# The first unit's u3 product moved ahead of the adjacency, and the loop turned to match

### What is the reference?

```python
h = x                                  # x: (16, 512, 256) fp32, adj: (512, 512)
for _ in range(3):
    a = einsum('nm,bmd->bnd', adj, h)  # in_mat and out_mat are both adj
    av = concatenate([a, a], -1)
    z = sigmoid(av @ w3.T + b3 + h @ u3.T + c3)
    r = sigmoid(av @ w4.T + b4 + h @ u3.T + c3)
    hv = tanh(av @ w5.T + b5 + (r * h) @ u5.T + c5)
    h = (1 - z) * h + z * hv
return layernorm(x + h)                # over the last axis
```

### What does the change do?

The loads of x and u3 are issued ahead of the adjacency. TensorE transposes x and u3 first, into banks 6 and 7 (x) and 4 (u3), and computes the u3 product of the first unit between the second and the third adjacency tile. The copy of x into `hT` moves from VectorE to ScalarE. In the loop, the u3 product of the next pair's first unit now ends an iteration instead of beginning one, ahead of the two waits that end it.

```diff
--- before.py
+++ after.py
@@ -167,9 +167,11 @@
         banks = [ctx.enter_context(nc.psum_tensor(f"bank{i}", [P, N], F32)) for i in range(8)]
 
         u_bank, ra_bank, z_bank, v_bank = banks[0:2], banks[2:4], banks[4:6], banks[6:8]
-        PREP = [("adj", 0, 4), ("adj", 1, 5), ("adj", 2, 6), ("adj", 3, 7),
-                ("u3", 0, 4), ("w4", 0, 5), ("w3", 0, 6), ("w5", 0, 7), ("u5", 0, 2)]
-        SPLIT = {what: q + 1 for q, (what, i, bank) in enumerate(PREP)}
+        PREP = [("u3", 0, 4), ("adj", 0, 5), ("adj", 1, 6), ("adj", 2, 7), ("adj", 3, 4),
+                ("w4", 0, 5), ("w3", 0, 6), ("w5", 0, 7), ("u5", 0, 4)]
+        FIRST_ADJ = 1
+        FIRST_REST = FIRST_ADJ + NT
+        x_bank = banks[6:8]
 
 
         x_loaded = [sem(f"x_loaded{s}") for s in range(SLOTS)]
@@ -290,10 +292,11 @@
 
             adj_rows = adj.rearrange("(t p) m -> p t m", p=P)
             columns = N // HALVES
+            sp.dma_start(x_in[0][:, :, :], x_rows[0]).then_inc(x_loaded[0], 16)
+            sp.dma_start(w_in["u3"][:, :, :], u3_w.rearrange("(t p) i -> p t i", p=P)).then_inc(w_loaded["u3"], 16)
             sp.dma_start(adj_in[:, :, 0:columns], adj_rows[:, :, 0:columns]).then_inc(adj_loaded[0], 16)
-            sp.dma_start(x_in[0][:, :, :], x_rows[0]).then_inc(x_loaded[0], 16)
             sp.dma_start(adj_in[:, :, columns:N], adj_rows[:, :, columns:N]).then_inc(adj_loaded[1], 16)
-            for w, src in (("u3", u3_w), ("w4", w4_w), ("w3", w3_w), ("w5", w5_w), ("u5", u5_w)):
+            for w, src in (("w4", w4_w), ("w3", w3_w), ("w5", w5_w), ("u5", u5_w)):
                 sp.dma_start(w_in[w][:, :, :], src.rearrange("(t p) i -> p t i", p=P)).then_inc(w_loaded[w], 16)
             sp.dma_start(x_in[1][:, :, :], x_rows[1]).then_inc(x_loaded[1], 16)
             sp.dma_start(x_mixed[1][:, :, :], x_mixed_rows[1]).then_inc(x_mixed_loaded[1], 16)
@@ -428,7 +431,7 @@
                     elif j == 0 and t == 0:
                         pe.wait_ge(nat_lo_ready, half(p, k, 1))
                     if j == 0 and first:
-                        pe.wait_ge(prep_lo, t + 1)
+                        pe.wait_ge(prep_lo, FIRST_ADJ + t + 1)
                     hi, lo = (n[s][:, t * D + j * P:t * D + (j + 1) * P] for n in (nat_hi, nat_lo))
                     done = product(ra_bank[j], hi, lo, adjT_hi[:, t, :], adjT_lo[:, t, :], t == 0, t == NT - 1)
                 done.then_inc(a_done, 1)
@@ -448,38 +451,48 @@
 
             for _ in range(WARM_UPS):
                 nc.tensor.transpose(v_bank[0][:, 0:P], ident[:, :], ident[:, :])
-            for q in range(NT):
-                if q == NT // HALVES:
-
-                    pe.wait_ge(x_loaded[0], 16)
-                    for j in range(HALVES):
-                        for t in range(NT):
-                            done = nc.tensor.transpose(u_bank[j][:, t * P:(t + 1) * P],
-                                                       x_in[0][:, t, j * P:(j + 1) * P], ident[:, :])
-                        done.then_inc(x_transposed, 1)
-                pe.wait_ge(adj_loaded[q // (NT // HALVES)], 16)
-                prepare(q)
+            pe.wait_ge(x_loaded[0], 16)
+            for j in range(HALVES):
+                for t in range(NT):
+                    done = nc.tensor.transpose(x_bank[j][:, t * P:(t + 1) * P],
+                                               x_in[0][:, t, j * P:(j + 1) * P], ident[:, :])
+                done.then_inc(x_transposed, 1)
+            pe.wait_ge(w_loaded["u3"], 16)
+            prepare(0)
+
+            def gate_input(p, k):
+                s = k % SLOTS
+                pe.wait_ge(h_lo_ready, half(p, k, 1))
+                for j in range(HALVES):
+                    weigh(u_bank[j], "u3", j, hT_hi[s], hT_lo[s]).then_inc(u_done, 1)
+
+            pe.wait_ge(adj_loaded[0], 16)
+            prepare(FIRST_ADJ)
+            pe.wait_ge(first_hT_ready, 1)
+            prepare(FIRST_ADJ + 1)
+            pe.wait_ge(prep_lo, 1)
+            gate_input(0, 0)
+            pe.wait_ge(adj_loaded[1], 16)
+            pe.wait_ge(first_hT_ready, HALVES)
+            prepare(FIRST_ADJ + 2)
+            prepare(FIRST_ADJ + 3)
             for j in range(HALVES):
                 adjacency(0, 0, j, first=True)
-            for q in range(NT, len(PREP)):
+            for q in range(FIRST_REST, len(PREP)):
                 w = PREP[q][0]
                 if w in w_sum:
                     pe.wait_ge(w_added, 1 + list(w_sum).index(w))
                 else:
                     pe.wait_ge(w_loaded[w], 16)
-                if w == PREP[-1][0]:
-                    pe.wait_ge(a_lo_ready, half(0, 0, 0))
                 prepare(q)
-            pe.wait_ge(prep_lo, SPLIT["u3"])
 
             def pair(p, last):
                 for k in range(UNITS):
                     s = k % SLOTS
 
 
-                    pe.wait_ge(h_lo_ready, half(p, k, 1))
-                    for j in range(HALVES):
-                        weigh(u_bank[j], "u3", j, hT_hi[s], hT_lo[s]).then_inc(u_done, 1)
+                    if k > 0:
+                        gate_input(p, k)
 
                     pe.wait_ge(a_lo_ready, half(p, k, 1))
                     if k == 0:
@@ -511,7 +524,7 @@
                                                        hT[1][:, j, t * P:(t + 1) * P], ident[:, :])
                         done.then_inc(last_transposed, 1)
                 else:
-
+                    gate_input(p, UNITS)
                     pe.wait_ge(z_ready, half(p, UNITS - 1, 1))
                     pe.wait_ge(v_ready, half(p, UNITS - 1, 1))
 
@@ -547,18 +560,28 @@
 
             act.wait_ge(scratch_ready, 1)
             load_table()
-            for q, (what, i, bank) in enumerate(PREP):
-                if q == NT // HALVES:
-                    new_rows(0, 0)
-                if what == "u3":
-                    for j in range(HALVES):
-                        act.wait_ge(x_transposed, j + 1)
-                        nc.scalar.copy(hT_hi[0][:, j, :], u_bank[j][:, :]).then_inc(h_hi_ready, 1)
-                    a_high(0, 0, 0)
-                    a_high(0, 0, 1)
+            def prepare_high(q):
+                what, i, bank = PREP[q]
                 act.wait_ge(prep_done, q + 1)
                 dst = adjT_hi[:, i, :] if what == "adj" else flat(wT_hi[what])
                 nc.scalar.copy(dst, banks[bank][:, :]).then_inc(prep_hi, 1)
+
+            for j in range(HALVES):
+                act.wait_ge(x_transposed, j + 1)
+                nc.scalar.copy(hT_hi[0][:, j, :], x_bank[j][:, :]).then_inc(h_hi_ready, 1)
+            prepare_high(0)
+            for j in range(HALVES):
+                act.wait_ge(h_lo_ready, j + 1)
+                nc.scalar.copy(hT[0][:, j, :], x_bank[j][:, :]).then_inc(first_hT_ready, 1)
+            prepare_high(FIRST_ADJ)
+            prepare_high(FIRST_ADJ + 1)
+            new_rows(0, 0)
+            prepare_high(FIRST_ADJ + 2)
+            prepare_high(FIRST_ADJ + 3)
+            a_high(0, 0, 0)
+            a_high(0, 0, 1)
+            for q in range(FIRST_REST, len(PREP)):
+                prepare_high(q)
 
             act.wait_ge(prep_lo, len(PREP))
 
@@ -669,22 +692,22 @@
                 nc.vector.tensor_tensor(w_sum[w], w_in[w][:, :, 0:D], w_in[w][:, :, D:2 * D],
                                         ALU.add).then_inc(w_added, 1)
 
-            for q in range(NT):
-                if q == NT // HALVES:
-                    new_rows_low(0, 0)
-                prepare_low(q)
             for j in range(HALVES):
                 dve.wait_ge(h_hi_ready, half(0, 0, j))
-                nc.vector.tensor_copy(hT[0][:, j, :], u_bank[j][:, :]).then_inc(first_hT_ready, 1)
-                nc.vector.tensor_tensor(hT_lo[0][:, j, :], u_bank[j][:, :], hT_hi[0][:, j, :],
+                nc.vector.tensor_tensor(hT_lo[0][:, j, :], x_bank[j][:, :], hT_hi[0][:, j, :],
                                         ALU.subtract).then_inc(h_lo_ready, 1)
+            prepare_low(0)
+            prepare_low(FIRST_ADJ)
+            prepare_low(FIRST_ADJ + 1)
+            new_rows_low(0, 0)
+            prepare_low(FIRST_ADJ + 2)
+            prepare_low(FIRST_ADJ + 3)
             add_weight_halves("w4")
             a_low(0, 0, 0)
             add_weight_halves("w3")
             add_weight_halves("w5")
-            prepare_low(NT)
             a_low(0, 0, 1)
-            for q in range(NT + 1, len(PREP)):
+            for q in range(FIRST_REST, len(PREP)):
                 prepare_low(q)
 
             dve.wait_ge(bias_loaded, 16 * len(BIASES))
```

### Where does the old version spend its time?

How to read it: one execution, slowest core, us unless ns; L and a number is a source line. 1 busy time by engine, 2 the same in 40 slices (tenths; PEclk the granted TensorE clock), 3 DMA queues, 4 the chain that set the end, 5 groups by cost and what they waited for, 6 DMA issues and landing times.

```text
span 953.1 us, 11675 instructions
## 1 busy us (share of the span) xinstructions
PE 937.3 (98%) x4098; PEld 766.0 (80%) x4098; DVE 817.3 (86%) x1366; ACT 472.2 (50%) x794; POOL 31.0 (3%) x37
## 2 busy tenths in 40 slices
PE   8999999999999999999999999999999999999994
PEld 7888888888888888888888888888888888888883
DVE  6878799888998889978898888988889888898877
ACT  5544555455544554455445554555445544554443
POOL 1000000000000000000000000000000000000005
PEclk9999999999999999999999999999999999999997
DMA  6321232223222321233113411242113321231111
GB/s 201 87 66 45 58 75 88 67 69 80 48 88 66 103 51 44 88 88 88 44 44 99 120 46 44 46 130 89 44 44 82 116 66 44 64 92 44 45 33 56
DMA packets 67360, 68.90 MB, mean 72 GB/s; under 512 B 5264, under 2 KB 62608, under 8 KB 67344
## 3 DMA queue, kind: packets, MB, share of 16 engines
q1 hardware_dynamic: 67184, 68.70, 26.4%
q0 software_dynamic: 160, 0.01, 0.0%
HBM read 19.40 MB, written 8.39 MB: 29 GB/s over the span
## 4 chain that ended last, share of the span: by engine, by line
PE 97%; POOL 1%; DMA 1%; issue 1%; DVE 1%; ACT 0%; POOLq 0%; SPq 0%; DVEq 0%
PE bank L409 32%; PE bank L408 32%; PE bank L410 32%; DMA adj_in<-in_adj_dram 1%; PE bank L444 0%; POOL hT L399 0%; POOL x_mixed L396 0%; DVE rh_lo L850 0%; POOL rstd L384 0%; DVE y L822 0%; POOLq L101 0%; DVE bank L842 0%; ACT z_sb L602 0%; ACT r_sb L590 0%; DVE rh L846 0%
## 5 line engine op out<-in xcount | busy, mean ns | idle before, releaser
L542 ACT CAST aT_hi<-bank 128x512 fp32r<-128x512 f32 x96 | 56.5, 588 | 206.3 <-PE bank L410 206.3
L409 PE MATMUL bank<-adjT_lo,nat_hi 128*128 128x512 f32 x384 | 153.2, 399 | 0.0
L408 PE MATMUL bank<-adjT_hi,nat_hi 128*128 128x512 f32 x384 | 151.4, 394 | 0.0
L410 PE MATMUL bank<-adjT_hi,nat_lo 128*128 128x512 f32 x384 | 150.5, 392 | 0.0
L842 DVE TENSOR_TENSOR bank<-bank,u_sb 128x512 f32<-128x512 f32 x96 | 67.2, 700 | 87.7 <-PE bank L410 85.3
L570 ACT ACTIVATE v_sb<-bank,bias 128x512 f32<-128x512 f32 x96 | 66.3, 690 | 80.5 <-PE bank L410 80.5
L723 DVE STREAM_TRANSPOSE h_blocks<-hT 128x512 f32<-128x512 f32 x94 | 102.9, 1095 | 0.0
L577 ACT COPY u_sb<-bank 128x512 f32<-128x512 f32 x96 | 56.4, 588 | 76.2 <-PE bank L410 76.2
L590 ACT ACTIVATE r_sb<-bank,bias 128x512 f32<-128x512 f32 x96 | 66.2, 690 | 55.5 <-DVE bank L842 55.4
L408 PEld LDWEIGHTS bank<-adjT_hi,nat_hi 128*128 128x128 f32 x384 | 72.1, 188 | 18.3
L410 PEld LDWEIGHTS bank<-adjT_hi,nat_lo 128*128 128x128 f32 x384 | 72.1, 188 | 17.2
(11 more groups left out here) (99 smaller groups left out, 1919.1 us busy)
## 6 DMA issues: line engine op xcount, KB each, us to landing
nat<-h_blocks SPq DMA_DIRECT2D x188, 128.0 KB, 2.7
x_in<-in_x_dram SPq DMA_DIRECT2D x16, 512.0 KB, 4.2
x_res<-x_in SPq DMA_DIRECT2D x16, 512.0 KB, 3.8
x_mixed<-in_x_dram SPq DMA_DIRECT2D x15, 512.0 KB, 4.1
hT<-x_blocks SPq DMA_DIRECT2D x60, 128.0 KB, 2.8
out_dram<-y SPq DMA_DIRECT2D x15, 512.0 KB, 4.9
adj_in<-in_adj_dram SPq DMA_DIRECT2D x2, 512.0 KB, 5.0
change<-in_L_gnn_u_w_dram SPq DMA_DIRECT2D x2, 256.0 KB, 7.9
```

Of the source, the lines that this page charges most:

```text
L408: nc.tensor.matmul(bank[:, :], w_hi, m_hi, start=first, stop=False)
L409: nc.tensor.matmul(bank[:, :], w_hi, m_lo, start=False, stop=False)
L410: return nc.tensor.matmul(bank[:, :], w_lo, m_hi, start=False, stop=last)
L542: nc.scalar.copy(aT_hi[:, j, :], ra_bank[j][:, :]).then_inc(a_hi_ready, 1)
```

### What were the times without the change?

| what | value |
|---|---|
| median of 3 runs | 955.45 us (955.29 to 958.05) |
| span of the profiled execution | 953.1 us |
| TensorE (PE) busy | 937.3 us, 98% |
| VectorE (DVE) busy | 817.3 us, 86% |
| ScalarE (ACT) busy | 472.2 us, 50% |
| share of TensorE in the chain of waits that ended last | 97% |
| waits of TensorE that the profile reports | 5.4 us at the end (L510), 2.0 us before the warm-up transposes, 0.9 us for the adjacency |

### Did it help?

About level: a run takes 0.32% more time than it did.

The changed kernel took 958.60 us (median of 7 runs, 957.37 to 960.14) against 955.45 for the kernel before (median of 7, 954.64 to 958.05): ratio 1.0032, 95% interval 1.0022 to 1.0041. It is slower by 3.15 us, and the time lies in the predicted range of 955.4 to 959.8. The ratio lies just over the bound of 0.3% and its interval on both sides of it, so whether "within 0.3%", the likeliest case of the prediction, or "slower by over 0.3%" came true is not settled. The profiled execution took 957.37 us, the shortest of the seven, with a span of 955.6 us; the one before had a span of 953.1.

What follows compares the result with a forecast made beforehand. The prediction took TensorE to bound the kernel and carry start losses to the end: w4 begins at about 21.5 after 2 us of idleness, everything 1.8 us later, so 955.45 + 1.8 = 957.3 us, range 955.4 to 959.8.

Steps and rivals of the forecast that it cites:

- within 0.3%: Outcome for the whole kernel: time within 0.3% of the kernel before; chance 0.72.
- slower by over 0.3%: Outcome for the whole kernel: more than 0.3% slower than the kernel before; chance 0.25.
- TensorE carries any delay of its first products to the end, one for one: From first real product to the last at 937 us TensorE has no reported wait, so start gains or losses carry through.
- turning the loop is worth nothing: In the loop: turning it moves only two waits that nobody sees, worth about zero.
- the u3 product would start at 8.3: At the start: after casts on ScalarE from 5.7 and subtractions on VectorE from 6.3, the u3 product can start at 8.3.
- the 12.0 that I had: At the start: u3 product takes 2.8, to 11.1; eight adjacency transposes take 0.9, to 12.0, when the adjacency products follow.
- w4 would wait for the last split, for 2 us, and begin at 21.5: Ahead of w4: transposes end at 19.4, splits later with nothing covering them; TensorE idles 2 us, w4 begins at about 21.5.
- I had written 3.9: From 17.6 to w4 at about 21.5: cast of a 0.64, subtractions 0.1 + 4 x 0.6 + 0.7, and 0.15 to start.
- I had 17.6: At the start: the 24 adjacency products take 5.6 us and end at 17.6.
- The sum: Whole kernel: everything after the start is 1.8 us later, so 955.45 + 1.8 = 957.3, which is 0.2%.
- the idleness might lower TensorE's clock: At the start: 2 us of idleness, or gaps before 8.3, lower the granted clock; 3 us at half rate cost 1.6: 959.

### Why was the prediction right, and where it was short?

The main cause of the measured 3.15 us: the first u3 product no longer stands between the weights' transposes and the first w4 product, where it had hidden the splits of the weights, so TensorE now sits idle there for 2.14 us until VectorE has made the last low part. When w4 was made to wait for its own split alone, the changed kernel took 955.83 us instead of 958.60, and its ratio to the kernel before was 1.0006 (0.9997 to 1.0015). The prediction named this cause and forecast 1.8 us for it; it was too small by 1.3.

- **That TensorE carries any delay of its first products to the end, one for one.** Right. The first w4 product began 2.43 us later (22.11 against 19.68) and the span was 2.5 us longer. Over seven traces the time from that product to the end was 933.1 to 933.5 us.
- **That turning the loop is worth nothing.** Right. The kernel before with the loop alone turned took 954.93 us, ratio 0.9996 (0.9987 to 1.0005).
- **That the u3 product would start at 8.3.** Short by 0.4: it started at 8.70. The chain of casts and subtractions was right: the low part of u3 ended at 8.07. But the transposes of two adjacency tiles stood ahead of the product in TensorE's queue, and my sum had no term for them or for the landing of their data. The data landed at 7.85, and the product followed the transposes at 8.70. Another execution of the same kernel had the data at 8.19 and was later throughout by 0.3. Where the data landed at 7.63 (with w4 waiting for its own split alone), the product still began at 8.66, since there the splits of x and u3 came later and the low part of u3 ended at 8.61. This term pushed the adjacency products from the 12.0 that I had to 12.38.
- **That w4 would wait for the last split, for 2 us, and begin at 21.5.** Right in kind and nearly in size: 2.14 us of idleness. After the adjacency products, w4 took 4.05 us to begin (18.06 to 22.11), where I had written 3.9 although my terms add up to 3.99. The adjacency products ended at 18.06, where I had 17.6. These small misses have the same sign, and together they make 0.6 us: 22.11 instead of 21.5.
- **The sum.** Before, TensorE had 5.13 us from the end of the adjacency products to w4 (14.55 to 19.68), and it was busy throughout with 20 transposes and the u3 product. Now the adjacency products end 3.51 later (18.06), 2.9 of it for the u3 product in its new place, and only 1.08 comes back (5.13 - 4.05), since the rest of its old place has turned into the wait: 3.51 - 1.08 = 2.43. My sum had 1.8, so 957.3; with the terms as traced it is 957.9. The medians show 3.15, and 2.7 when the two kernels were timed once more. The two traced executions of the changed kernel, 957.37 and 957.71, were each the shortest of their seven, so the rest of 0.3 to 0.7 lies in executions that no trace shows, and its cause stays open. The range held the time, but the chance of 0.72 for "within 0.3%" looks too high: the sum stood 1 us from that bound, and a landing some tenths of a us later, which moved the time by as much in the repeat, was not weighed at all.
- **That the idleness might lower TensorE's clock.** It did not here: after 2.14 us of idleness the w4 products came every 0.23 us, as before, with the granted clock at 1.00. Elsewhere TensorE was slow after idleness. With the order of loads alone changed in the kernel before, TensorE was idle for 3.11 us; the next 24 transposes took 4.9 us, nearly twice the time that they take otherwise, and that kernel took 959.28 us. The Trainium skill, "TensorE: Matmul & The Clock Gate", Part 1, says that idleness puts the array back to 1.2 GHz, and activity to 2.4. The pace of these transposes agrees with it. But the trace does not show that the idleness was the cause: the 14 warm-up transposes right ahead of it were as slow (about 3.0 us, 0.21 each), so the pace may not have risen yet.

With the u3 product put back behind the weights' transposes, and everything else of the change kept, the kernel took 957.10 us: the wait for the splits was gone, and 1.3 to 1.5 us with it. What was left, 1.8 us over before, belongs to the rest of the change: since turning the loop costs nothing, to loading x and u3 ahead of the adjacency and splitting them first. Its adjacency products began at 11.58 instead of 8.87, and TensorE had waited 1.56 us for the first half of the adjacency, 0.42 ahead of the second, and 0.68 for the low part of x as the adjacency products take it (`nat`). The kernel before with the new order of loads alone took 959.28 us, 4.0 over. So moving the u3 product ahead did fill a hole, but one that the new order of loads had itself opened; and it left a second one in the place where it had been.

### What carries over to other kernels?

Work that fills a hole at one place is worth little if it leaves a hole where it stood: before moving such a filler, look at which wait stands right behind it and when that wait's last releaser ends. When the filler has to go, check whether the wait behind it asks for more than its next instruction needs; here one wait for nine splits, narrowed to the one that w4 reads, gave back nearly the whole loss. In an engine's queue, work whose data are ready still waits for whatever stands ahead of it: here the u3 product had its operands at 8.07 and began at 8.70.

### What did the runs show of the hardware that was not expected?

**The order of the loads changed how fast the DMA engines moved the data.** The first windows, with the DMA engines' mean busy share and GB/s as the last two columns. In the kernel before:

```profile
4.00:7.00 3.00, 3.00 (x22) 2.71 (x20) 0.69 (x2) 1.31 (x3) 0.00 (x0) 1.00 1.07 356
7.00:12.00 5.00, 4.08 (x23) 3.38 (x23) 4.47 (x9) 2.91 (x7) 3.72 (x5) 1.00 1.06 381
```

In the changed kernel:

```profile
4.00:7.00 3.00, 2.41 (x18) 2.17 (x16) 0.81 (x2) 1.43 (x3) 0.00 (x0) 1.00 0.91 271
7.00:12.00 5.00, 4.15 (x24) 3.55 (x25) 3.57 (x6) 3.23 (x7) 2.49 (x4) 1.00 1.05 391
```

Between 4 and 7 us the changed kernel moved 271 GB/s and the kernel before 356, and afterwards they moved about the same. All five traces with x and u3 first show 236 to 271 there, and both with the adjacency first 335 and 356; with the order of loads alone changed in the kernel before it was 244. That makes some 0.25 MB less by 7 us (3 us x 85 GB/s, an estimate), half of one half of the adjacency, and so it bears on why its first half landed only at 7.63 to 8.32. What slows the transfers was not tried.

**The granted clock does not always show TensorE's slow pace.** The window of the kernel with the new order of loads alone in which transposes took 0.20 us each still has 1.00 as its granted clock (the column ahead of the DMA share):

```profile
10.00:12.00 2.00, 2.00 (x11) 2.00 (x10) 1.75 (x3) 1.69 (x4) 1.93 (x3) 1.00 1.05 386
```

Eleven transposes are busy in two us there, against eight in 0.85 us otherwise. The warm-up transposes are as slow, also at a shown 1.00 (the second line is the window of the kernel before):

```profile
1.96 3.25 PE L451 MATMUL bank<-ident 128*128 128x128 f32 x14 [1.96 <-POOL ident L364]
...
2.00:4.00 2.00, 2.00 (x10) 2.00 (x11) 0.00 (x0) 0.23 (x2) 0.00 (x0) 1.00 1.01 293
```

How long the slow pace lasts differs between executions: the eight transposes of x that follow took 0.88 us from the first to whatever came next in the changed kernel, 1.17 with the u3 product put back and 1.38 with w4 waiting for its own split, and the casts and subtractions behind them came later with it (the subtraction for u3 began at 7.39, 7.75 and 7.93). So near the start of a span the pace of known instructions is the better witness.
